# First attention: contexts and output weights as fp16 pairs, a token-major sum over heads, and values from fp16 pairs

## The chip, the cores and the metric

The kernel runs on one core of a Trainium2 chip. The metric is the device time of one execution in microseconds (us); lower is better. TensorE (PE) multiplies, and loads its weights on a path of its own (PEld); VectorE (DVE), ScalarE (ACT) and GpSimd (POOL) do the element-wise work; SyncE (SP) issues most DMAs.

## The reference

The input is x, 2048 tokens of 128 features. Two blocks follow each other; each normalises x, takes an attention s and a feed-forward g of the normalised tokens, and adds their product:

```
xn = _layernorm(x);  s = _L0_attn_ref(xn, ...);  g = _silu(_L0_ffn_ref(xn, ...));  x = x + s * g
xn = _layernorm(x);  s = _L1_attn_ref(xn, ...);  g = _silu(_L1_ffn_ref(xn, ...));  x = x + s * g
```

The change lies in the attention of the first block, with 16 heads of 64 features over all 2048 tokens:

```
Q, K, V = (x @ W.T + b).reshape(B, N, 16, 64)          # W, b: Wq, bq, and so on
scores = einsum('bnhd,bmhd->bhnm', Q, K) * (SCALE * adaptive_scale)[None, :, None, None]
attn = einsum('bhnm,bmhd->bnhd', softmax(scores), V).reshape(B, N, 1024)
y = x + (attn @ Wo.T + bo)
return (y - mean(y)) / sqrt(var(y) + 1e-5) * gamma + beta
```

The feed-forward of the first block is itself a small attention and eight experts of 512; the second block has an attention in groups of 256 tokens and eight experts of 256 with a shared one.

## The kernel before

The program runs in stages: load and normalise with the first block's feed-forward (`gate_of_first_block`), the first attention (`attention_of_first_block`), the end of the first block (`end_of_first_block`), the second block.

**Values.** The first attention starts with a stretch numbered head -1. `unit_of_values` computes the values of a tile of 128 tokens and of half the heads: 512 columns, from fp32 activations `xnT` and fp32 weights `wv`, and a bias by a matmul of `all_ones` with `v_bias`, whose two rows are the fp32r rounding and its remainder. ScalarE and GpSimd split each result into an fp16 high and low half in `values`. The same stretch has the projections of heads 0 and 1 and the maxima of head 0.

**A head.** Then each of 16 heads has 64 steps: 4 blocks of 512 queries, and in each 16 tiles of 128 keys. One step k issues, in this order on TensorE: the scores (two fp16 matmuls of 512 columns, `k_stack` against `q_stack` and `k_low` against `q_row`), then the job of this step if it has one, a projection if it has one, the matmuls of a row maximum if it has one, and then the value matmuls of four steps earlier (LAG 4): twelve of 64 or 65 columns, from the upper half of `prob`, from `prob_low`, and the two halves of the values, into one of two context banks. ScalarE takes the exponential of the scores into `prob` (fp32), and GpSimd makes `prob_low`, the fp32 value less its upper half. `prob` and `prob_low` have PBUF = 7 buffers.

**Score banks.** Scores have two PSUM banks, taken in turn. A job uses a bank of this rotation too (`SHARED_USES`): whoever comes next in the order gets the other bank, and must wait (`shared_bank_free`) until the exponential, or the job's reader, has emptied it two uses earlier.

**Maxima.** Softmax subtracts a row maximum that is computed ahead, for the next head. `MAX_AT` places 16 maxima per head, in each block of 16 steps at 8, 11, 15 and 18, counted from the block's start. A maximum is four matmuls of 512 columns into four banks, and one VectorE reduction of 2048 elements (`reduce_max` in `maximum`); the next maximum's matmuls wait for this reduction.

**Projections.** One per block, at step 5 of it (`PROJ_AT`), for the head after the next: three fp16 matmuls of 512 columns. ScalarE writes the fp32 result `kq32` and one step later the rounded `k_stack`; at the step after that VectorE's `low` (L1022) subtracts the two and writes `q_stack`; DMAs on SP move the halves about.

**Contexts.** At step 6 of a block (`CONTEXTS_AT`) VectorE's `contexts` takes the finished block before: a reciprocal (L993), and a product (L997) into the fp32 buffer `contexts`, which holds two heads side by side.

**Jobs.** N transposes the maxima into a row (all heads, steps 8 and 40). After each pair of heads, for each block of 512 tokens: T transposes the pair's contexts (four fp32 transposes), ScalarE copies them to `contextsT` (L925), and W, four steps later, multiplies them with the pair's output weights `wo` (one fp32 matmul of 512 columns); VectorE adds the result to the sum `yT`, features on the partitions, one step later (L1004). Of the four sets T and W of a pair three stand in the odd head, from steps 25, 41 and 57, and the fourth at steps 9 and 13 of the even head that follows.

**Weights.** At step 62 of a head `weights` (L1009 to L1015) splits the projection weights of the head after the next two.

**End.** `end_of_first_block` transposes `yT` to tokens on the partitions (16 fp32 transposes, four copies by ScalarE), normalises it, multiplies by the gate and adds. Its VectorE part starts with `places`, which waits for tables that GpSimd makes.

## Time and profile before

| | |
|---|---|
| time, median of 3 runs | 1780.32 us (1779.81 to 1780.67) |
| the profiled execution | 1780.57 us |
| its span | 1778.8 us, mean granted TensorE clock 0.950 |
| busy in the span | PE 1552.5 us (87%), POOL 1332.9 (75%), DVE 1104.6 (62%), ACT 1044.9 (59%) |

The stages, with busy times in us and the granted TensorE clock, as a table of four stretches of the trace has them:

| stretch, us | what | PE | DVE | ACT | POOL | clock |
|---|---|---|---|---|---|---|
| 0 to 300 | norm and feed-forward of the first block | 228.3 | 232.8 | 185.0 | 125.0 | 0.91 |
| 300 to 383 | values, first projections and maxima | 57.4 | 44.3 | 47.5 | 43.6 | 0.89 |
| 383 to 1490 | 16 heads of 64 steps | 1081.5 | 694.0 | 698.9 | 1049.5 | 1.00 |
| 1490 to 1779 | end of the first block, second block | 185.3 | 133.6 | 113.6 | 114.7 | 0.83 |

A granted clock of 1.00 is 2.4 GHz. A timeline row gives the start in us from the start of the span, the busy time in us, the engine, the line of the kernel, the operation, output and inputs by name, their shapes (partitions x elements) and types, how many instructions the row joins, and in brackets the idle time of the engine just before and what ended it. A head takes about 70 us in the third stretch; heads 1 and 5, for example, start at 450 and 730 us.

### The profile page before, as it was taken

The page shows a single profiled execution, that of the slowest core. Times are in us where ns is not written, and L with a number is a line of the kernel's source. Part 1 is how long each engine was busy: PE and PEld are TensorE (multiplying, and loading weights), DVE is VectorE, ACT ScalarE, POOL GpSimd, SP SyncE. Part 2 cuts the span into 40 slices and gives each one's busy share as a digit, 9 for nine tenths or more (in the row PEclk, how much of TensorE's full clock was granted, in tenths as well). Part 3 has the DMA queues.
Part 4 walks back from the last instruction along what each step waited for, and adds up shares of the span by engine and source line. Part 5 has one row for each costly group of instructions (what it writes and reads, how often), then busy time and mean ns, then how long its engine had stood idle before and what let it go on. Part 6 is the DMA issues. An engine that isn't in the chain of part 4 may idle for free. (4 is left out here: it accounts for less than half of the span.)

```text
span 1778.8 us, 45199 instructions
## 1 busy us (share of the span) xinstructions
PE 1552.5 (87%) x18021; PEld 931.6 (52%) x18021; DVE 1104.6 (62%) x1301; ACT 1044.9 (59%) x1820; POOL 1332.9 (75%) x1275
## 2 busy tenths in 40 slices
PE   4788894879999999999999999999999996578772
PEld 2566672335555555555555555555555553434552
DVE  6488897566666666666766766666766612762334
ACT  2477773756666666666666666666666663257431
POOL 2155653569999999999999999999999996183143
PEclk8699997989999999999999999999999997689997
DMA  1111200110001101010100001000100002123002
GB/s 61 49 51 69 70 25 17 46 25 20 23 20 25 26 18 26 19 25 19 26 23 21 23 20 28 18 24 20 25 17 18 3 2 89 51 73 89 13 31 89
DMA packets 54477, 59.43 MB, mean 33 GB/s; under 512 B 12017, under 2 KB 47481, under 8 KB 53114
## 3 DMA queue, kind: packets, MB, share of 16 engines
q1 hardware_dynamic: 51970, 51.83, 10.3%
q0 software_dynamic: 2304, 4.76, 0.8%
q8 instruction: 144, 2.36, 0.6%
q14 instruction: 59, 0.48, 0.1%
HBM read 25.93 MB, written 8.53 MB: 19 GB/s over the span
## 5 line engine op out<-in xcount | busy, mean ns | idle before, releaser
L984 POOL TENSOR_TENSOR prob_low<-prob 128x512 f16<-128x512 f32 x1024 | 1049.5, 1054 | 64.6 <-ACT prob L944 52.1
L944 ACT ACTIVATE prob<-ps 128x512 f32<-128x512 f32 x1024 | 605.1, 598 | 398.6 <-PE ps L862 397.3
L1027 DVE TENSOR_REDUCE top<-ps 128x1 f32<-128x2048 f32 x256 | 586.0, 2289 | 219.3 <-PE ps L888 219.2
L808 PEld LDWEIGHTS ps<-values,prob 128*128 128x128 bf16 x4096 | 383.6, 97 | 211.5 <-POOL prob_low L984 71.5
L808 PE MATMUL ps<-values,prob 128*128 128x65 f16 x4096 | 485.1, 194 | 2.2 <-POOL prob_low L984 1.6
L810 PE MATMUL ps<-values,prob 128*128 128x64 f16 x4096 | 482.4, 195 | 0.0
L811 PE MATMUL ps<-values,prob_low 128*128 128x65 f16 x4096 | 479.8, 192 | 0.0
L810 PEld LDWEIGHTS ps<-values,prob 128*128 128x128 bf16 x4096 | 384.7, 98 | 92.1 <-issue 10.6
L862 PE MATMUL ps<-q_row,k_low 65*128 65x512 f16 x1024 | 391.5, 382 | 0.0
L861 PE MATMUL ps<-q_stack,k_stack 128*128 128x512 f16 x1024 | 388.9, 380 | 1.3 <-ACT prob L944 1.2
L811 PEld LDWEIGHTS ps<-values,prob_low 128*128 128x128 f16 x4096 | 384.0, 99 | 0.0
L490 POOL TENSOR_TENSOR f_hidden<-f_hidden,f_weight 128x512 f32<-128x512 f32 x64 | 98.2, 1538 | 117.7 <-ACT f_hidden L472 117.7
L887 PE MATMUL ps<-k_stack,q_row 64*128 64x512 f16 x512 | 155.0, 383 | 26.6 <-DVE top L1027 24.5
L1022 DVE TENSOR_TENSOR q_stack<-kq,k_stack 128x512 f16<-128x512 f32 x64 | 73.4, 1147 | 154.0 <-ACT k_stack L935 154.0
L888 PE MATMUL ps<-k_stack,q_upper 64*128 64x512 f16 x512 | 155.1, 383 | 0.0
L533 DVE TENSOR_TENSOR f_hidden_lo<-f_hidden,f_hidden_hi 128x512 fp32r<-128x512 f32 x128 | 130.3, 1057 | 0.0
L472 ACT ACTIVATE f_hidden<-ps,f_b 128x512 f32<-128x512 f32 x128 | 88.0, 688 | 42.2 <-PE ps L403 40.3
L1734 POOL DMA_INDIRECT chosen<-f_y_sorted,f_rows x40 | 38.7, 969 | 94.7 <-DVE f_y_sorted L1706 88.3
L861 PEld LDWEIGHTS ps<-q_stack,k_stack 128*128 128x128 f16 x1024 | 99.0, 97 | 4.6 <-ACT prob L944 3.2
L862 PEld LDWEIGHTS ps<-q_row,k_low 65*128 65x128 f16 x1024 | 99.3, 97 | 0.6 <-issue 0.6
L887 PEld LDWEIGHTS ps<-k_stack,q_row 64*128 64x128 f16 x512 | 28.4, 94 | 130.3 <-DVE top L1027 71.3
L463 ACT ACTIVATE f_hidden_hi<-f_hidden 128x512 fp32r<-128x512 f32 x128 | 79.8, 624 | 10.5 <-POOL f_hidden L490 10.5
(309 smaller groups left out, 2071.9 us busy)
## 6 DMA issues: line engine op xcount, KB each, us to landing
f_weight<-combine SPq DMA_DIRECT2D x8, 1024.0 KB, 4.8
f_w_raw<-in_f_w SPq DMA_DIRECT2D x16, 256.0 KB, 2.8
q_row<-k_stack SPq DMA_DIRECT2D x64, 64.0 KB, 2.0
q_upper<-k_stack SPq DMA_DIRECT2D x64, 64.0 KB, 2.1
k_low<-q_stack SPq DMA_DIRECT2D x64, 64.0 KB, 2.0
k_stack<-k_stack SPq DMA_DIRECT2D x64, 64.0 KB, 1.9
q_stack<-q_row SPq DMA_DIRECT2D x64, 64.0 KB, 1.9
yT<-in_f_w SPq DMA_DIRECT2D x9, 384.0 KB, 3.1
```

Of the source, the lines that this page charges most:

```text
L490: eng.tensor_tensor(blk(hr, k % SLOTS), blk(hr, k % SLOTS), blk(cb[half], k // FT0), ALU.mult).then_inc(weighted[k % 2], 1)
L533: dve.tensor_tensor(blk(h_lo, k), blk(hr, k), blk(h_hi, k).bitcast(F32), ALU.subtract).then_inc(h_low, 1)
L808: pe.matmul(o, buf(prob_high, j), v[:, 0:OW], start=(mt == 0 and j == 0), stop=False, skip_group_check=True)
L810: pe.matmul(o[:, 0:HD], buf(prob_high, j), v[:, OW:VW], start=False, stop=False, skip_group_check=True)
L811: mm = pe.matmul(o, buf(prob_low, j), v[:, 0:OW], start=False, stop=(mt == NT - 1), skip_group_check=True)
L861: pe.matmul(unit_bank(u), k_stack[s][:, m], blk(q_stack[s], nb), start=True, stop=False)
L862: pe.matmul(unit_bank(u), k_low[s][0:HD + 1, m], blk(q_row[s], nb)[0:HD + 1, :], start=False, stop=True).then_inc(scored, 1)
L887: pe.matmul(bank(M_BANK + mb), q_row[s][0:HD, q], blk(k_stack[s], mb)[0:HD, :], start=True, stop=True)
L888: mm = pe.matmul(bank(M_BANK + mb + 1), q_upper[s][HD:P, q], blk(k_stack[s], mb + 1)[HD:P, :], start=True, stop=True)
L944: act.activation(blk(prob, u % PBUF), unit_bank(u), ACT.Exp).then_inc(exp_done, 1)
L984: pool.tensor_tensor(blk(prob_low, u % PBUF), blk(prob, u % PBUF), blk(prob_high, u % PBUF), ALU.subtract).then_inc(low_done, 1)
L1027: dve.reduce_max(top[:, at:at + 1], ps[:, M_BANK:M_BANK + NB, :].rearrange("p b w -> p (b w)"), AX_X).then_inc(max_taken, 1)
```

## The change

- **Values.** `wv` is split by VectorE, ahead of the first head's weights, into an fp16 pair `wv_part` (cast, then subtraction; 128x1024 each), which lies in the space of `prob_low`. A unit of values is now four fp16 matmuls: high by high, high by low, low by high, and the bias, which is an fp16 pair too.
- **Contexts.** The product goes to an fp32 scratch `context32` of 256 elements; a cast and a subtraction by VectorE make the fp16 halves `context[0]` and `context[1]`, in the space of the fp32 buffer.
- **Output weights.** `split_wo` at step 21 of each odd head makes the fp16 pair `wo_part` of 64 times the weights (two VectorE operations of 128x128). SP loads the next pair's weights once the split of this pair is done, no longer after its last W.
- **Jobs.** T becomes T0 and T1, each four fp16 transposes (128x128) of one half and a copy by ScalarE into `contextT`. W comes one step later than before and is twelve fp16 matmuls of 128 columns with the contexts as weights, so its result has tokens on the partitions. VectorE adds 1/64 of it to the sum, in one operation.
- **The sum** is token-major from the start: `yT` holds the normalised tokens (written there by the first stage in place of a buffer of its own), plus the bias as a row (VectorE, at the last step of head -1). The 16 transposes and four copies at the end of the block go.
- `ident16`, the fp16 identity, is made at the start. Some buffers move or share space.

```diff
     if h % 2 and 0 < h < H:
         for n in range(NB - 1):
-            jobs[16 * n + 25] = ("T", h // 2, n)
-            jobs[16 * n + 29] = ("W", h // 2, n)
+            jobs[16 * n + 25] = ("T0", h // 2, n)
+            jobs[16 * n + 28] = ("T1", h // 2, n)
+            jobs[16 * n + 30] = ("W", h // 2, n)
...
-                    sp.wait_ge(job_ready, JOB["W", h // 2 - 1, NB - 1] + 1)
+                    sp.wait_ge(wo_split, h // 2 * 2)
                     load_wo(h // 2)
...
-                elif kind == "T":
+                elif kind in ("T0", "T1"):
                     pe.wait_ge(ctx_ready, (2 * i + 1) * NB + n + 1)
+                    turned = out.bitcast(F16)
                     for t in range(TPB):
-                        mm = pe.transpose(out[:, t * P:(t + 1) * P],
-                                          ctxt[:, (n * TPB + t) * P:(n * TPB + t + 1) * P], ident[:, :])
+                        mm = pe.transpose(turned[:, t * P:(t + 1) * P],
+                                          context[kind == "T1"][:, (n * TPB + t) * P:(n * TPB + t + 1) * P], K.ident16[:, :])
                     mm.then_inc(job_ready, 1)
                 else:
-                    pe.wait_ge(job_done, JOB["T", i, n] + 1)
-                    pe.wait_ge(wo_loaded, i * 16 + 16)
-                    pe.matmul(out, wo[:, :], ctxT[:, :], start=True, stop=True).then_inc(job_ready, 1)
+                    pe.wait_ge(job_done, JOB["T1", i, n] + 1)
+                    pe.wait_ge(wo_split, i * 2 + 2)
+                    for t in range(TPB):
+                        c, o = slice(t * P, (t + 1) * P), out[:, t * D:(t + 1) * D]
+                        pe.matmul(o, contextT[0][:, c], wo_part[0][:, :], start=True, stop=False)
+                        pe.matmul(o, contextT[0][:, c], wo_part[1][:, :], start=False, stop=False)
+                        mm = pe.matmul(o, contextT[1][:, c], wo_part[0][:, :], start=False, stop=True)
+                    mm.then_inc(job_ready, 1)
...
-                pe.matmul(out, xnT[:, t * P:(t + 1) * P], blk(wv, half), start=True, stop=False)
+                x_high, x_low = K.xn_high[:, t * P:(t + 1) * P], K.xn_low[:, t * P:(t + 1) * P]
+                pe.matmul(out, x_high, blk(wv_part[0], half), start=True, stop=False)
+                pe.matmul(out, x_high, blk(wv_part[1], half), start=False, stop=False)
+                pe.matmul(out, x_low, blk(wv_part[0], half), start=False, stop=False)
                 pe.matmul(out, all_ones[:, :], blk(v_bias, half), start=False, stop=True).then_inc(v_mm, 1)
...
                 dve.wait_ge(o_rz_ready, h * NB + nb + 1)
-                dve.tensor_tensor(dst, done[:, :, 0:HD], each(rz[:, :], HD), ALU.mult).then_inc(ctx_ready, 1)
+                dve.tensor_tensor(whole, done[:, :, 0:HD], each(rz[:, :], HD), ALU.mult).then_inc(ctx_step, 1)
+                dve.wait_ge(ctx_step, (h * NB + nb) * 2 + 1)
+                dve.tensor_copy(high, whole).then_inc(ctx_step, 1)
+                dve.wait_ge(ctx_step, (h * NB + nb) * 2 + 2)
+                dve.tensor_tensor(low, whole, high, ALU.subtract).then_inc(ctx_ready, 1)
+
+            def split_wo(i):
+                dve.wait_ge(wo_loaded, i * 16 + 16)
+                dve.tensor_scalar(wo_part[0][:, :], wo[:, :], WO_SCALE, None, ALU.mult).then_inc(wo_split, 1)
+                dve.wait_ge(wo_split, i * 2 + 1)
+                dve.scalar_tensor_tensor(out=wo_part[1][:, :], in0=wo[:, :], scalar=WO_SCALE, in1=wo_part[0][:, :],
+                                         op0=ALU.mult, op1=ALU.subtract).then_inc(wo_split, 1)
...
-                    dve.tensor_tensor(blk(yT, n), blk(yT, n), job_bank(j), ALU.add).then_inc(job_done, 1)
+                    dve.scalar_tensor_tensor(out=blk(yT, n), in0=job_bank(j), scalar=1.0 / WO_SCALE, in1=blk(yT, n),
+                                         op0=ALU.mult, op1=ALU.add).then_inc(job_done, 1)
...
+            dve.tensor_copy(wv_part[0], wv).then_inc(v_bias_step, 1)
+            dve.wait_ge(v_bias_step, 3)
+            dve.tensor_tensor(wv_part[1], wv, wv_part[0], ALU.subtract).then_inc(v_bias_step, 1)
             weights(0)
...
                     if h < 0 and k == STEPS - 1:
-                        dve.tensor_scalar(yT[:, :], xnT[:, :], K.col(C_BO), None, ALU.add).then_inc(y_started, 1)
+                        tiles = yT[:, :].rearrange("p (t d) -> p t d", d=D)
+                        dve.tensor_tensor(tiles, tiles, spread(K.row("bo"), NT), ALU.add).then_inc(y_started, 1)
                         dve.wait_ge(y_started, 1)
+                    if h % 2 and h > 0 and k == WO_AT:
+                        split_wo(h // 2)
```

VectorE's order in the second block of an odd head (steps 18 to 32), before. L1027 is a maximum, L1022 the split of a projection, L1004 the addition of a product to the sum:

```order
L1027 TENSOR_REDUCE top<-ps 128x1 x4
L993 RECIPROCAL o_rz0<-ps 128x4
L997 TENSOR_TENSOR contexts<-ps,o_rz0 128x4x64
L1022 TENSOR_TENSOR q_stack1<-kq32_1,k_stack1 128x512
L1027 TENSOR_REDUCE top<-ps 128x1 x2
L1004 TENSOR_TENSOR yT<-yT,ps 128x512
```

The same place after the change, where the lines are L1061, L1056 and L1037:

```order
L1061 TENSOR_REDUCE top<-ps 128x1 x4
L1027 TENSOR_SCALAR a0_wo_part0<-a0_wo 128x128
L1029 SCALAR_TENSOR_TENSOR a0_wo_part1<-a0_wo,a0_wo_part0 128x128
L1014 RECIPROCAL o_rz0<-ps 128x4
L1019 TENSOR_TENSOR context32<-ps,o_rz0 128x256
L1021 CAST contexts<-context32 128x4x64
L1023 TENSOR_TENSOR contexts<-context32,contexts 128x4x64
L1056 TENSOR_TENSOR q_stack1<-kq32_1,k_stack1 128x512
L1061 TENSOR_REDUCE top<-ps 128x1 x2
L1037 SCALAR_TENSOR_TENSOR yT<-ps,yT 128x512
```

Ahead of the split of the projection (L1056, before L1022) stand four operations more; in the other blocks it is the cast and the subtraction of the contexts alone.

VectorE at step 62 of an odd head, before:

```order
L1027 TENSOR_REDUCE top<-ps 128x1 x2
L1004 TENSOR_TENSOR yT<-yT,ps 128x512
L1009 CAST w_high0<-w_kq0 128x128
L1010 TENSOR_SCALAR kq_cols0<-head_cols0 128x1
L1013 TENSOR_TENSOR w_low0<-w_kq0,w_high0 128x128
L1015 TENSOR_TENSOR kq_cols0<-head_cols0,kq_cols0 128x1
L1027 TENSOR_REDUCE top<-ps 128x1 x2
```

And after:

```order
L1061 TENSOR_REDUCE top<-ps 128x1 x2
L1043 CAST w_high0<-w_kq0 128x128
L1044 TENSOR_SCALAR kq_cols0<-head_cols0 128x1
L1047 TENSOR_TENSOR w_low0<-w_kq0,w_high0 128x128
L1049 TENSOR_TENSOR kq_cols0<-head_cols0,kq_cols0 128x1
L1037 SCALAR_TENSOR_TENSOR yT<-ps,yT 128x512
L1061 TENSOR_REDUCE top<-ps 128x1 x2
```

The addition to the sum has moved behind the weights of the next head.

ScalarE in the same odd head, from the split of the projection of its second block to the next projection, before:

```order
L935 ACTIVATE k_stack0<-ps,kq_cols1 128x512
L944 ACTIVATE prob<-ps 128x512 x3
L925 ACTIVATE contextsT<-ps 128x512
L944 ACTIVATE prob<-ps 128x512 x12
L931 ACTIVATE kq32_0<-ps,kq_cols1 128x512
```

And after:

```order
L956 ACTIVATE k_stack0<-ps,kq_cols1 128x512
L965 ACTIVATE prob<-ps 128x512 x3
L946 ACTIVATE contextT0<-ps 128x512
L965 ACTIVATE prob<-ps 128x512 x3
L946 ACTIVATE contextT1<-ps 128x512
L965 ACTIVATE prob<-ps 128x512 x9
L952 ACTIVATE kq32_0<-ps,kq_cols1 128x512
```

One copy between exponentials has become two, three exponentials apart.

## Rows read from the trace of the kernel before

**Rows 1.** Waits of TensorE, 383 to 1490 us: waiter, releaser; total us, times, longest.

```profile
PE ps L887 <- DVE top L1027: 16.4, 13, 1.7
...
PE ps L808 <- POOL prob_low L984: 1.6, 4, 0.5
```

**Rows 2.** Timeline of TensorE, an odd head (head 5), first score matmuls of five steps.

```profile
756.98 0.38 PE L861 MATMUL ps<-q_stack,k_stack 128*128 128x512 f16 x1
...
758.26 0.39 PE L861 MATMUL ps<-q_stack,k_stack 128*128 128x512 f16 x1
...
761.34 0.38 PE L861 MATMUL ps<-q_stack,k_stack 128*128 128x512 f16 x1
...
763.14 0.38 PE L861 MATMUL ps<-q_stack,k_stack 128*128 128x512 f16 x1
...
763.95 0.38 PE L861 MATMUL ps<-q_stack,k_stack 128*128 128x512 f16 x1
```

**Rows 3.** Timeline of ScalarE, the exponential of the step with the transposes.

```profile
757.61 0.60 ACT L944 ACTIVATE prob<-ps 128x512 f32<-128x512 f32 x1 [0.82 <-PE ps L862]
```

**Rows 4.** Timeline of TensorE, second block: first and last of twelve fp16 matmuls.

```profile
1659.98 0.23 PE L1605 MATMUL ps<-f_x_sorted,f_w_high 128*128 128x128 f16 x1 [1.69 <-ACT f_x_sorted L1658]
...
1660.85 0.22 PE L1607 MATMUL ps<-f_x_sorted,f_w_low 128*128 128x128 f16 x1
```

**Rows 5.** Timeline of VectorE, head 5, around the context of its second block.

```profile
740.57 2.29 DVE L1027 TENSOR_REDUCE top<-ps 128x1 f32<-128x2048 f32 x1 [0.40 <-PE ps L888]
...
750.55 2.29 DVE L1027 TENSOR_REDUCE top<-ps 128x1 f32<-128x2048 f32 x1 [0.76 <-PE ps L888]
...
752.96 0.42 DVE L997 TENSOR_TENSOR contexts<-ps,o_rz 128x256 f32<-128x256 f32 x1
755.85 0.96 DVE L1022 TENSOR_TENSOR q_stack<-kq,k_stack 128x512 f16<-128x512 f32 x1 [2.46 <-ACT k_stack L935]
```

**Rows 6.** Timeline of GpSimd: the same place, and the last run of 112 joined.

```profile
755.23 1.04 POOL L984 TENSOR_TENSOR prob_low<-prob 128x512 f16<-128x512 f32 x1
756.38 1.33 POOL L984 TENSOR_TENSOR prob_low<-prob 128x512 f16<-128x512 f32 x1
...
1377.36 111.86 POOL L984 TENSOR_TENSOR prob_low<-prob 128x512 f16<-128x512 f32 x112 [0.22 <-ACT prob L944]
```

**Rows 7.** Timeline of VectorE, the weights at step 62 of heads 2 and 5.

```profile
588.30 0.82 DVE L1009 CAST w_high<-w_kq 128x128 f16<-128x128 f32 x1
...
589.15 1.03 DVE L1013 TENSOR_TENSOR w_low<-w_kq,w_high 128x128 f16<-128x128 f32 x1
...
799.36 0.37 DVE L1009 CAST w_high<-w_kq 128x128 f16<-128x128 f32 x1
```

**Rows 8.** Timeline of VectorE and GpSimd, step 39 of heads 4 and 6.

```profile
703.68 3.25 DVE L1022 TENSOR_TENSOR q_stack<-kq,k_stack 128x512 f16<-128x512 f32 x1 [2.47 <-ACT k_stack L935]
...
711.41 1.04 POOL L984 TENSOR_TENSOR prob_low<-prob 128x512 f16<-128x512 f32 x1 [1.59 <-ACT prob L944]
...
843.63 1.20 DVE L1022 TENSOR_TENSOR q_stack<-kq,k_stack 128x512 f16<-128x512 f32 x1 [2.47 <-ACT k_stack L935]
```

**Rows 9.** Timeline of VectorE, the start of the first attention.

```profile
306.77 0.95 DVE L1032 CAST v_bias<-contexts 1x1024 fp32r<-1x1024 f32 x1 [6.96 <-DMA contexts<-in_a_wv]
307.76 1.21 DVE L1034 TENSOR_TENSOR v_bias_low<-contexts,v_bias 1x1024 fp32r<-1x1024 f32 x1
308.90 0.21 DVE L1009 CAST w_high<-w_kq 128x128 f16<-128x128 f32 x1
...
332.31 2.29 DVE L1027 TENSOR_REDUCE top<-ps 128x1 f32<-128x2048 f32 x1 [0.70 <-PE ps L888]
```

**Rows 10.** Timelines of VectorE and TensorE, the end of the first attention.

```profile
1490.07 0.42 DVE L997 TENSOR_TENSOR contexts<-ps,o_rz 128x256 f32<-128x256 f32 x1
...
1492.38 2.05 PE L833 MATMUL ps<-contextsT,a_wo 128*128 128x512 f32 x2 [0.73 <-issue]
...
1501.62 0.38 DVE L1102 TENSOR_REDUCE places_same<-ident 128x8 f32<-128x128 f32 x1 [6.47 <-POOL places_steps L1093]
```

72 lines of the change are left out of this document (39 added, 33 removed).

## The prediction

> **What bounds the kernel now.** I read the views in this order: page parts 1 and 2 for the stages, the waits of TensorE, then the timelines of one head, engine by engine. The first attention fills 383 to 1490 us: 16 heads of 64 steps; a step is two score matmuls of 512 columns, one exponential, one low half on GpSimd and twelve value matmuls of 65 columns. GpSimd looks like the bound (one low half each 0.999 us, 111.86 us for 112 [rows 6]), but in this whole stretch TensorE waited 16.4 us for the maxima of VectorE and only 1.6 us for GpSimd [rows 1]. So up to the middle of head 14 the end is set by TensorE's own work and by the chain that takes the maxima; only the last 112 low halves run without a gap and set the end themselves [rows 6]. A plain step takes TensorE 0.81 us (763.14 to 763.95) [rows 2]. 512 columns at 2.4 GHz (granted clock 1.00 in these heads) are 0.213 us, so the twelve value matmuls take 0.38, 0.032 each for 65 columns: 0.027 of columns and 0.005 on top.
>
> **Part 1, start of the attention: +1.9 us.** VectorE splits the value bias, then makes the first head's weights at 308.90; TensorE's first projection waits for them [rows 9]. The change puts a 128x1024 cast and a 128x1024 subtraction ahead. The subtraction costs 1.21 as the one of the bias; the cast 0.5 to 0.95 (the bias cast took 0.95 beside memsets), I take 0.65. Bounds 1.6 and 2.2. The value matmuls shrink from five passes of 512 columns to four, but the stage runs at the pace of the maxima (reduction 2.29, idle 0.70 for TensorE's four matmuls [rows 9]): nothing gained. The new bias row addition of 2048 elements meets GpSimd's first low halves, in a place where GpSimd still has gaps: 0, at most 1.
>
> **Part 2, transposes and product: +6.2 us.** Before, the step with the four transposes takes 1.28 (756.98 to 758.26) and the one with the product 1.80 (761.34 to 763.14), so one set adds 0.47 + 0.99 = 1.46 to TensorE [rows 2]. Now two steps have four fp16 transposes each and one has twelve 128-column products. By columns alone that is 2 x 4 x 0.058 + 12 x 0.058 = 1.16, a gain of 0.30. But a job takes a turn in the pair of score banks, so the next scores need the bank of the step's own exponential: that ran 757.61 to 758.21 [rows 3], and the next scores started at 758.26. The 1.28 is set by this, not by the transposes. So each of the two transpose steps still costs 0.47. The product can start 0.47 after its step's scores start (the same rule, for the step before), takes 0.70, and the value matmuls 0.38: 1.55, or 0.74 more than 0.81. Set: 0.47 + 0.47 + 0.74 = 1.68 against 1.46, **+0.22**. There are 32 sets; three in head 15 lie under GpSimd and one is the tail, so 28 x 0.22 = 6.2. Bounds: -0.30 x 28 = -8.4 if the bank does not bind; fp16 matmuls of 128 columns late in the kernel follow each other by 0.87 / 11 = 0.079 [rows 4], which gives +13. I take 0.058 since the value matmuls with their weight loads keep that overhead at full clock.
>
> **Part 3, contexts on VectorE.** Each of 64 contexts gets a cast and a subtraction of 256 elements, both from SBUF. What such an operation costs beside a busy GpSimd is in the rows: the split of the keys (L1022, 512 elements) starts at 755.85, GpSimd's operation ends at 756.27, the split ends 0.54 later at 756.81, and GpSimd's next one ends at 757.71 instead of 757.27, 0.44 late [rows 5, 6]. Small ones fare the same: 0.82 for a cast and 1.03 for a subtraction of 128 elements, one GpSimd operation each [rows 7], while alone the cast takes 0.21 [rows 9]. The Trainium skill's page "SBUF — State Buffer", section "Who interferes with whom", says that the pair is an exclusive lock, which the operation that comes second gets only after the first has finished; these rows agree, but the same subtraction once took 3.25 us across three GpSimd operations [rows 8], which the rule does not allow for. So I work with: each waits for the running GpSimd operation, then runs 0.15 (cast) or 0.27 (subtraction).
> In place (head 5, step 22): the context product ends at 753.38 [rows 5]; the cast gets the port at 754.23 and ends at 754.38; the subtraction gets it at 755.28 and ends at 755.56, before L1022 arrives at 755.85. VectorE's idle 2.46 covers both. But GpSimd is late by about 0.2, so L1022 ends at 757.00, not 756.81; where GpSimd had a gap, +0.1. I take 0.15. The next reduction follows L1022 without idle, and TensorE's next maxima wait for it, so this passes on. In the blocks where another job delays TensorE first the reduction is idle 0.40 [rows 5], which hides it: 56 splits, 28 with that cover, 7 counted below, 21 x 0.15 = **3.2**. In the last stretch, set by GpSimd, 7 contexts delay it by 0.23 each (half of 0.44, and the cast little): **+1.6**.
>
> **Part 4, the split of the output weights: +8.7 us.** In odd heads step 21 has two more, ahead of the contexts. The reduction ends at 752.84; first one to 753.31, second to 754.38, context product to 755.05, cast to 755.43, subtraction to 756.61, L1022 to 758.05: 1.24 after 756.81 [rows 5, 6]. No cover there: 7 x 1.24 = 8.7. Bounds 0 (none waits for the port: all end by 754.8) and 16. Also in odd heads up to 11 the next head's weights now come before the product's addition (the order of step 62), out of the gap that the product left on GpSimd (there the cast took 0.37 [rows 7]): the reduction after it 0.36 late, 6 x 0.36 = **2.2**, bounds 0 and 6.
>
> **Part 5, what goes away: -9.5 us.** In heads 0, 2, 4, 8, 10 and 12 L1022 at step 39 takes 3.25 us and GpSimd is then idle 1.59 for lack of scores; in head 6 it arrives 0.05 earlier against GpSimd's operation and takes 1.20 [rows 8]. The new operations move that phase: GpSimd's boundaries near it come at 703.62 and 704.62, L1022 arrives at 703.68 and ends at about 705.2, which the cover of 0.40 hides. 6 x 1.59 = 9.5. Bounds 0 and 9.5.
>
> **Part 6, the end: +0.6 us.** After the last low half the context path is serial: cast and subtraction +0.7 (the product of the same size takes 0.42), a second transpose and copy +0.3, and twelve products at the low clock 12 x 0.11 against 2.05 [rows 10], -0.4. Taking the 16 transposes and four copies out of the next block gains nothing: VectorE there waits 6.47 us for GpSimd's tables, until 1501.62 [rows 10], and starts its statistics after that in any case.
>
> **Sum** against the profiled execution's 1780.57: +1.9 + 6.2 + 3.2 + 1.6 + 8.7 + 2.2 - 9.5 + 0.6 = +14.9, so 1795 us; the median of before, 1780.32, is the same within 0.02%.
>
> **Rivals.** *The port is lost (slower still).* With GpSimd late by 0.2, its next low half is ready when L1022 asks, so there is no gap of 0.11 as at 756.27 to 756.38 [rows 6]. If GpSimd then keeps the port once more, L1022 ends 1.19 late: 21 blocks x 1.19 and 21 with cover x 0.8 make 42 in place of 3.2: 1833 us. Rows 8 speak for it, 1.03 in rows 7 against. *The long waits stay*: 1795 + 9.5 = 1804. *No queue in odd heads*, part 4 near 0: 1785. *Faster*: the transpose steps are bound by columns and not by the bank (part 2 -8.4), and parts 3 and 4 hide in VectorE's idle 2.46: 1795 - 14.6 - 3.2 - 8.7 = 1768. The trace's 0.05 us between exponential and scores speaks against it; it decides the case if a step with transposes takes 1.05. *No effect at all*, since each part lies under GpSimd: 1780; only 1.6 us of waits speak for that [rows 1].
> The page's rule alone (each locked operation stops GpSimd for its whole length) is a rival when GpSimd is the bound: 63 x 0.42 = 26 us, 1807 with nothing else; I give it 0.05, as the waits of rows 1 show no such bound.
>
> **Chances.** Forecast (1787 to 1802) 0.45, port lost 0.16, long waits stay 0.11, odd heads free 0.07, page's rule 0.05, faster 0.11, no effect 0.05. A measurement of this kernel can tell about 0.2%, 3.6 us. Faster 0.12, same 0.08, slower 0.80. The range reaches into the two outer cases, 1770 to 1833, and leaves out some 0.15.
>
> **What would show it.** Steps of 1.28 at both transpose jobs and about 1.55 at the product; casts and subtractions of contexts near 0.8 to 1.2 us each; L1022 in odd heads starting right after VectorE's queue; its longest below 2 us; TensorE's waits for the maxima changed from 16.4 by the terms of parts 3 to 5; the statistics after the attention still released by GpSimd. Wrong if L1022's median is near 2 (port lost), or if transpose steps take 1.05.

## The result, and the profile after

| | before | changed |
|---|---|---|
| median | 1780.43 us, 5 runs (1779.81 to 1781.49) | 1788.88 us, 5 runs (1787.34 to 1793.60) |
| ratio | | 1.0053, 95% interval 1.0036 to 1.0069 |
| profiled execution | 1780.57 us | 1787.34 us, span 1785.6, granted clock 0.950 |

The kernel became 8.5 us slower, 6.8 us in the profiled executions. A second set of six executions of the changed kernel (e12 below) gave 1788.82 us and the ratio 1.0053 again (1.0040 to 1.0067). Forecast were 1795 us and a range of 1770 to 1833.

The waits of TensorE in the 16 heads, changed kernel (compare [rows 1]):

```profile
PE ps L908 <- DVE top L1061: 14.7, 22, 1.0
PE ps L835 <- ACT prob L965: 6.5, 28, 0.2
PE ps L820 <- POOL prob_low L1005: 2.0, 6, 0.5
```

The sum is about what it was, but there are 22 waits where 13 were, and the longest is 1.0 us, not 1.7: something long went, and many short ones came. Where, the first score matmul of each step shows: both kernels have 1024 of them in the same order, so the difference of their starts, step by step, is the shift of the changed kernel. Between heads of one kind it repeats within 0.08 us:

| length of a head, us | before | changed | steps at which the shift jumps |
|---|---|---|---|
| 5 (all odd ones from 1 to 13 alike) | 71.08 | 72.46 | +0.70 by step 28; +0.21 in each of three sets of jobs |
| 4 (2, 8, 10 and 12 alike) | 68.80 | 67.88 | +0.21 for the set; +0.08 by step 28; -1.72 by step 44; +0.52 by step 60 |
| 6 | 67.20 | 67.92 | +0.21 for the set; +0.47 by step 60 |
| 14, and 15 to its last low half | 63.73, 66.56 | 64.25, 67.93 | GpSimd's stretch |

**The jobs.** Timeline of TensorE in the changed kernel, head 5, first score matmuls: of step 25 (T0) and the next, step 28 (T1) and the next, step 30 (product) and the next; compare [rows 2]:

```profile
757.66 0.38 PE L882 MATMUL ps<-q_stack,k_stack 128*128 128x512 f16 x1
758.95 0.39 PE L882 MATMUL ps<-q_stack,k_stack 128*128 128x512 f16 x1
...
761.91 0.38 PE L882 MATMUL ps<-q_stack,k_stack 128*128 128x512 f16 x1
763.20 0.39 PE L882 MATMUL ps<-q_stack,k_stack 128*128 128x512 f16 x1
764.01 0.38 PE L882 MATMUL ps<-q_stack,k_stack 128*128 128x512 f16 x1
765.54 0.38 PE L882 MATMUL ps<-q_stack,k_stack 128*128 128x512 f16 x1
```

1.29, 1.29 and 1.53 us; a set adds 0.48 + 0.48 + 0.72 = 1.68 to three plain steps, as forecast.

**VectorE's queue in an odd head.** Timeline of VectorE, the same head, where [rows 5] were:

```profile
753.44 0.56 DVE L1027 TENSOR_SCALAR a_wo_part<-a_wo 128x128 f16<-128x128 f32 x1
754.03 1.03 DVE L1029 SCALAR_TENSOR_TENSOR a_wo_part<-a_wo,a_wo_part 128x128 f16<-128x128 f32 x1
754.99 0.17 DVE L1014 RECIPROCAL o_rz<-ps 128x4 f32<-128x4 f32 x1
755.19 0.42 DVE L1019 TENSOR_TENSOR context<-ps,o_rz 128x256 f32<-128x256 f32 x1
755.65 0.47 DVE L1021 CAST contexts<-context 128x256 f16<-128x256 f32 x1
756.15 1.14 DVE L1023 TENSOR_TENSOR contexts<-context,contexts 128x256 f16<-128x256 f32 x1
757.21 1.52 DVE L1056 TENSOR_TENSOR q_stack<-kq,k_stack 128x512 f16<-128x512 f32 x1
758.66 2.28 DVE L1061 TENSOR_REDUCE top<-ps 128x1 f32<-128x2048 f32 x1
```

The same reduction in the kernel before:

```profile
756.74 2.28 DVE L1027 TENSOR_REDUCE top<-ps 128x1 f32<-128x2048 f32 x1
```

Counted from the head's start (730.09 and 730.74 us) the reduction starts 1.27 us later than before, but the scores are only 0.70 late at step 28.

**Even heads.** VectorE and GpSimd, changed kernel, head 4, steps 54 to 56:

```profile
720.12 1.15 DVE L1023 TENSOR_TENSOR contexts<-context,contexts 128x256 f16<-128x256 f32 x1
722.18 1.52 DVE L1056 TENSOR_TENSOR q_stack<-kq,k_stack 128x512 f16<-128x512 f32 x1 [0.92 <-ACT k_stack L956]
...
722.12 1.03 POOL L1005 TENSOR_TENSOR prob_low<-prob 128x512 f16<-128x512 f32 x1
```

GpSimd began 0.06 us before L1056 came, so L1056 waited for a whole operation and took 1.52 us. Before, the split of this step took 0.96:

```profile
722.05 0.96 DVE L1022 TENSOR_TENSOR q_stack<-kq,k_stack 128x512 f16<-128x512 f32 x1 [2.46 <-ACT k_stack L935]
```

And the long splits of step 39 are gone. All 64 splits, changed kernel and then before (min, median and max in ns):

```profile
L1056 DVE TENSOR_TENSOR q_stack<-kq,k_stack x64: 691/1082/1526, 314.5 to 1354.7; 128x512 f16<-128x512 f32 x64
```
```profile
L1022 DVE TENSOR_TENSOR q_stack<-kq,k_stack x64: 691/962/3248, 312.5 to 1349.4; 128x512 f16<-128x512 f32 x64
```

**Start and end.** VectorE, changed kernel (compare [rows 9, 10]); the last two rows are the end, the last addition and the statistics' first operation:

```profile
309.03 0.67 DVE L1069 CAST prob_low<-contexts 128x1024 f16<-128x1024 f32 x1
309.73 1.23 DVE L1071 TENSOR_TENSOR prob_low<-contexts,prob_low 128x1024 f16<-128x1024 f32 x1
310.88 0.22 DVE L1043 CAST w_high<-w_kq 128x128 f16<-128x128 f32 x1
...
1501.77 0.69 DVE L1037 SCALAR_TENSOR_TENSOR yT<-ps,yT 128x512 f32<-128x512 f32 x1 [3.10 <-PE ps L850]
1508.93 0.38 DVE L1142 TENSOR_REDUCE places_same<-ident 128x8 f32<-128x128 f32 x1 [6.47 <-POOL places_steps L1133]
```

The weights of the first head are 1.98 us later. The statistics after the attention still wait 6.47 us for GpSimd's tables, to the digit as before. GpSimd starts on these tables 0.28 us after the last addition in both kernels, so the path to that addition still counts. The addition before:

```profile
1494.46 0.69 DVE L1004 TENSOR_TENSOR yT<-yT,ps 128x512 f32<-128x512 f32 x1 [3.97 <-PE ps L833]
```

From the end of the last low half to the end of this addition it was 5.93 us before and is 5.86 now.

### The profile page after: what moved, and what is told of

Its sections match the earlier page's. It is cut to its first block and busy times, and to the rows that moved or that the text cites. A ratio compares the mean times of both kernels' runs of the same rounds, so it can differ in the third digit from the quotient of the medians.

```text
span 1785.6 us, 46333 instructions
## 1 busy us (share of the span) xinstructions
PE 1540.3 (86%) x18485; PEld 931.9 (52%) x18485; DVE 1242.1 (70%) x1447; ACT 1057.3 (59%) x1848; POOL 1352.7 (76%) x1275
## 3 DMA queue, kind: packets, MB, share of 16 engines
q1 hardware_dynamic: 51970, 51.89, 10.3%
## 5 line engine op out<-in xcount | busy, mean ns | idle before, releaser
L1005 POOL TENSOR_TENSOR prob_low<-prob 128x512 f16<-128x512 f32 x1024 | 1069.1, 1073 | 51.4 <-ACT prob L965 48.7
L1061 DVE TENSOR_REDUCE top<-ps 128x1 f32<-128x2048 f32 x256 | 586.0, 2289 | 182.3 <-PE ps L909 182.1
L1056 DVE TENSOR_TENSOR q_stack<-kq,k_stack 128x512 f16<-128x512 f32 x64 | 75.7, 1183 | 43.5 <-ACT k_stack L956 43.5
```

The costliest lines, as they stand in the source:

```text
L1005: pool.tensor_tensor(blk(prob_low, u % PBUF), blk(prob, u % PBUF), blk(prob_high, u % PBUF), ALU.subtract).then_inc(low_done, 1)
L1061: dve.reduce_max(top[:, at:at + 1], ps[:, M_BANK:M_BANK + NB, :].rearrange("p b w -> p (b w)"), AX_X).then_inc(max_taken, 1)
```

## The experiments

Time is stated as the ratio to runs of the kernel before on the same chip. "Shift" is the difference of score starts, as above. Shifts are exact to some 0.03 us; whole times are not: the first head starts anywhere between 380.0 and 383.6 us in the fourteen traces, with like code ahead of it, and executions of one kernel differ by 5 us and more. Where the two disagree, the shifts carry the verdict.

### e1: one small copy ahead of the split of step 39, in the kernel before

```diff
                 dve.wait_ge(proj_done, f * NB + n + 1)
+                if n == 2 and f >= 2 and f % 2 == 0:
+                    dve.tensor_copy(spare[:, 0:1], k_stack[s][:, n * BLK:n * BLK + 1])
                 dve.tensor_tensor(blk(q_stack[s], n), kq32[n % 2][:, :], blk(k_stack[s], n), ALU.subtract).then_inc(split, 1)
```

> The kernel before with one thing more: ahead of the split L1022 at step 39 of the even heads VectorE copies one column of 128 values (some 0.1 us). In the kernel before this split arrives 0.33 us after the start of GpSimd's operation and takes 3.25 us in six heads; in head 6 it arrives 0.38 after that start and takes 1.20. Theory A, the arrival time decides: with the copy it arrives at 0.4 to 0.45 and takes about 1.2, in all six heads; the scores that were 1.6 to 1.7 us late there are not, so the time falls by 6 x 1.7 = 10 us, to about 1770 (1768 to 1773). Theory B, the 3.25 us come from what stands around it in the program (the same three GpSimd operations are ready in any case): still 3.25 us, 1780 (1779 to 1782). If A holds, the gain of 10 us that the changed kernel shows at this place has nothing to do with the fp16 pairs.

1780.9 us, ratio 1.000 (0.9988 to 1.0012). VectorE, head 4:

```profile
706.60 0.16 DVE L1024 COPY spare<-k_stack 128x1 f16<-128x1 f16 x1 [2.47 <-ACT k_stack L936]
706.67 3.18 DVE L1025 TENSOR_TENSOR q_stack<-kq,k_stack 128x512 f16<-128x512 f32 x1
```

Theory A fell: the split came 0.07 us later and all seven took 3.15 to 3.18 us, head 6's too.

### e2: part 3 alone

```diff
+                dve.wait_ge(ctx_ready, h * NB + nb + 1)
+                dve.tensor_copy(high, dst).then_inc(spare_step, 1)
+                dve.wait_ge(spare_step, (h * NB + nb) * 2 + 1)
+                dve.tensor_tensor(low, dst, high, ALU.subtract).then_inc(spare_step, 1)
```

> The kernel before with part 3 of the prediction alone: each of the 64 contexts is also cast to an fp16 half and subtracted from it (256 elements each, into buffers that nobody reads); the contexts, jobs and sum stay as they are. Theory A (phases): the six long splits at step 39 go (-10.4 us, as in the changed kernel), the split at step 55 of even heads ends 0.5 us later (+3.6), GpSimd's last stretch is 0.2 late for each context (+1.5): 1775 (1773 to 1778), faster than before with more work in it. Theory B (lengths only): each locked subtraction holds GpSimd and through it the others, the long splits stay: 21 x 0.15 + 1.6 = +5, 1785. Theory C (GpSimd is the bound): 63 x 0.42 = +26, 1807.

1778.2 us (1773.1 to 1782.9), ratio 0.9988 (0.9973 to 1.0002): by whole times no gain is shown, and the median lies just above theory A's 1773 to 1778. The profiled execution (1775.3 us, span 1773.6) is one of the shorter ones. By its shifts theory A holds at each place: -1.72 by step 44 in six heads, +0.47 to +0.53 by step 60 in seven, odd heads at most 0.08 longer, heads 14 and 15 together 1.7; from the start of head 0 to the last low half the kernel takes 3.95 us less than before. The long split takes 1.53 us now (VectorE, head 4, step 39):

```profile
700.91 1.14 DVE L1005 TENSOR_TENSOR spare_low<-contexts,spare_high 128x256 f16<-128x256 f32 x1
702.97 1.53 DVE L1030 TENSOR_TENSOR q_stack<-kq,k_stack 128x512 f16<-128x512 f32 x1 [0.92 <-ACT k_stack L938]
```

So in this execution the pairs of the contexts more than pay for themselves: they remove the long waits by a shift in time, not by doing less. The longer executions of this version were not traced.

### e3: the split of the output weights at step 12

```diff
-WO_AT = 21
+WO_AT = 12
```

> The changed kernel with the split of the output weights at step 12 of the odd heads in place of step 21: between the maxima of steps 11 and 15, where VectorE is idle for 1.57 us. The two operations take 0.56 and 1.03 us. Theory A (it costs by the queue ahead of L1056 at step 23): the 0.69 us at steps 24 to 28 of seven odd heads go, 4.8 us, and nothing comes for them: 1784 against 1788.9 for the changed kernel. Theory B (the lock costs wherever it is taken): the 0.69 us come again at steps 12 to 16, 1789. Of the changed kernel's profiled 1787.3 theory A makes 1782.5.

1783.5 us, ratio 1.0022 (1.0010 to 1.0035). Against the changed kernel the shift jumps by -0.70, -0.71, -0.70, -0.73, -0.69, -0.70, -0.68 by step 28 of the seven odd heads, and nowhere else: 4.9 us, theory A. The two operations cost as much as ever, in another place (VectorE, head 5):

```profile
744.99 0.49 DVE L1027 TENSOR_SCALAR a_wo_part<-a_wo 128x128 f16<-128x128 f32 x1
745.52 1.03 DVE L1029 SCALAR_TENSOR_TENSOR a_wo_part<-a_wo,a_wo_part 128x128 f16<-128x128 f32 x1
```

### e4: both halves transposed in one job

```diff
-            jobs[16 * n + 25] = ("T0", h // 2, n)
-            jobs[16 * n + 28] = ("T1", h // 2, n)
+            jobs[16 * n + 25] = ("T", h // 2, n)
...
-                    for t in range(TPB):
+                    for t in range(2 * TPB):
```

> The changed kernel with T0 and T1 as one job at T0's place: eight fp16 transposes into one bank, one copy of 1024 elements by ScalarE; the product stays where it is. Theory A (a transpose step costs 0.47 us by the bank and the exponential, whatever stands in it): one such step of each of 28 sets goes, -0.47; the copy takes about 0.43 longer, so the scores two steps on wait for their bank until 0.11 later: -0.36 a set, -10 us, 1779 (1776 to 1783) against 1788.9. Theory B (the transposes themselves cost): eight transposes take what two times four did, 1788 to 1790. Theory C: the longer copy holds up the exponentials and GpSimd starves: 1795 or more.

1781.8 us, ratio 1.0013 (1.0000 to 1.0027). The shift against the changed kernel is -0.48 at each step that had T1, theory A, less 0.10 a set for the longer copy. At the ends of six heads 0.57 comes back, where the scores wait for the bank that VectorE's addition, now behind the weights, frees late. The bank rule shows in TensorE's first scores of steps 25, 26 and 27, and ScalarE's copy:

```profile
756.29 0.38 PE L881 MATMUL ps<-q_stack,k_stack 128*128 128x512 f16 x1
757.58 0.39 PE L881 MATMUL ps<-q_stack,k_stack 128*128 128x512 f16 x1
758.49 0.39 PE L881 MATMUL ps<-q_stack,k_stack 128*128 128x512 f16 x1
```
```profile
757.42 1.02 ACT L945 ACTIVATE contextT<-ps 128x1024 f16<-128x1024 f16 x1
```

With eight transposes the step is 1.29 us long, as with four; the next one is 0.91 us in place of 0.81. Heads 1 to 14 are 7.9 us shorter in sum, without the stall of head 14, which is what follows. VectorE and then GpSimd, head 14:

```profile
1411.41 9.17 DVE L1020 CAST contexts<-context 128x256 f16<-128x256 f32 x1
```
```profile
1407.41 13.02 POOL L1004 TENSOR_TENSOR prob_low<-prob 128x512 f16<-128x512 f32 x13
1426.67 1.04 POOL L1004 TENSOR_TENSOR prob_low<-prob 128x512 f16<-128x512 f32 x1 [6.24 <-PE ps L822]
```

A cast that took 0.33 us elsewhere waited while GpSimd ended one operation and did eight more, until GpSimd had no more work; the scores were then 9.5 us late. The twelve executions fall apart into 1779.3 to 1782.0 (eight) and 1785.9 to 1789.6 (four); the traced one is of the upper group.

### e5 and e9: GpSimd, or the request, a little later

e5, in the kernel before:

```diff
+                if u // STEPS % 2 == 0 and u % STEPS == 37:
+                    pool.memset(spare[:, :], 0.0)
```

> The kernel before with one thing more: ahead of its low half of step 37 in each even head GpSimd sets 8 columns to zero (some 0.1 to 0.2 us). Reason: in the kernel before and in e1 all 13 splits at step 39 that took 3.15 to 3.25 us have one thing in common: the exponential that GpSimd's next low half needs ended 0.22 to 0.26 us before GpSimd's running operation did; in head 6, where it was 0.20, the split took 1.20, and wherever it was 0.3 or more (all contexts, and the splits of e2 and of the changed kernel) it took its turn after the running operation. Theory A (this coincidence lets GpSimd keep the shared port): with GpSimd 0.1 to 0.2 later it is 0.35 to 0.45, the split takes 1.2 to 1.5, each of six heads is 1.6 shorter as head 6 is: 1770 (1769 to 1774). Theory B (a split at this place always waits until GpSimd runs out of work): 3.2 us again, 1780.

1781.2 us, ratio 1.0012 (1.0003 to 1.0021). GpSimd was only 0.03 to 0.04 us later, so the 0.35 to 0.45 us that theory A asked for never came about and it stays untested here: six splits took 3.25 to 3.29, one (head 2) 1.28.

e9 has e1's copy five times, of one column each:

```diff
+                    for c in range(5):
+                        dve.tensor_copy(spare[:, c:c + 1], k_stack[s][:, n * BLK + c:n * BLK + c + 1])
```

> The kernel before with five one-column copies by VectorE, not one (e1), ahead of the split L1022 at step 39 of the even heads. e1's one copy delayed the split by 0.07 us, so it now arrives some 0.65 us after the start of GpSimd's operation. So far, with GpSimd's next operation ready in time, requests of VectorE that came 0.29 to 0.44 us after that start were passed over by three GpSimd operations in 19 of 21 splits, while none of 240 that came at 0.05 to 0.23 and none of 90 that came at 0.5 to 0.9 were. Theory A (it is the moment of the request): at 0.65 the split takes its turn after the running operation and ends where a 1.20 us one does; six heads are 1.6 to 1.7 us shorter: 1770 (1768 to 1773), 10 us faster with 28 useless instructions more. Theory B (a split whose GpSimd successor is ready only 0.25 us before it must start is passed over whenever it asks): 2.9 us, 1780.

1780.6 us, ratio 0.9998 (0.9989 to 1.0007). The split asked 0.65 us after GpSimd's start, and six of seven took 2.93:

```profile
705.00 0.40 DVE L1025 COPY spare<-k_stack 128x1 f16<-128x1 f16 x5 [2.47 <-ACT k_stack L936]
705.32 2.93 DVE L1026 TENSOR_TENSOR q_stack<-kq,k_stack 128x512 f16<-128x512 f32 x1
```

The moment of the request doesn't decide. What goes with the long splits, all traces together say; here the kernel before, at head 6's short split (ScalarE's exponential of step 39, GpSimd's low half of step 38):

```profile
843.49 0.60 ACT L944 ACTIVATE prob<-ps 128x512 f32<-128x512 f32 x1
```
```profile
843.25 1.03 POOL L984 TENSOR_TENSOR prob_low<-prob 128x512 f16<-128x512 f32 x1
```

The exponential ends about 0.20 us before the low half; in the heads with long splits it is 0.24. Over all fourteen traces, 784 splits of 512 columns:

```
exponential of the next low half ends,             splits   passed over
before the running low half of GpSimd ends
under 0.09 us, or after it                            554        0
0.09 to 0.22 us                                        49        0
0.223 to 0.289 us                                      32       31
0.30 to 0.48 us                                        18        0
over 0.48 us                                          131        0
```

The bounds are drawn from these same traces, and 31 of the 32 splits between 0.223 and 0.289 stand at step 39 of an even head (the other is e10's in head 0). Of VectorE's other operations with all operands in SBUF only one-column copies of e1 and e9 came in that stretch, 36 of them, and none took over 0.16 us; no cast or subtraction of contexts came there.

### e6 and e7: the three repairs together, and a high half from PSUM

e6 has e3's and e4's edits and the product two steps earlier:

```diff
-            jobs[16 * n + 30] = ("W", h // 2, n)
+            jobs[16 * n + 28] = ("W", h // 2, n)
...
-        jobs[14] = ("W", h // 2 - 1, NB - 1)
+        jobs[12] = ("W", h // 2 - 1, NB - 1)
```

> The changed kernel with three edits: T0 and T1 as one job (as in e4), the product two steps earlier (steps 12, 28, 44, 60), so that VectorE's addition comes ahead of the next head's weights, and the split of the output weights at step 12 (as in e3). If the effects add up: -4.9 for the split (e3), 28 x 0.47 = -13.2 for the transpose steps (e4 showed it at each), and none of the 0.57 us that the scores after the product waited in e4 for the addition behind the weights. From the changed kernel's 1788.9 that makes 1770.8 (1768 to 1775), 9.5 us below the kernel before. Rival: as in e4, a cast or a subtraction of VectorE loses the port to GpSimd for several operations in one of the heads, in a part of the executions, 7 to 9 us each: median 1774 to 1779 with a wide spread.

1783.4 us, ratio 1.0019 (1.0010 to 1.0028): no sum of e3 and e4. e3's 0.70 is there seven times, but of e4's gain in a set (0.48 less 0.10) only 0.03 is left: at step 28 VectorE is in a reduction and adds late, and the scores wait for the bank (VectorE, head 5; then TensorE's waits):

```profile
759.44 2.29 DVE L1060 TENSOR_REDUCE top<-ps 128x1 f32<-128x2048 f32 x1 [1.11 <-PE ps L908]
761.65 0.68 DVE L1036 SCALAR_TENSOR_TENSOR yT<-ps,yT 128x512 f32<-128x512 f32 x1
```
```profile
PE ps L881 <- DVE yT L1036: 6.6, 28, 0.2
```

In head 15 of the profiled execution, the longest of the eleven, a cast took 8.81 us.

e7 is e6 with this:

```diff
-                dve.tensor_copy(high, whole).then_inc(ctx_step, 1)
+                dve.tensor_tensor(high, done[:, :, 0:HD], each(rz[:, :], HD), ALU.mult).then_inc(ctx_step, 1)
```

> e6 with one edit more: the high half of a context is a second product of the PSUM bank, written as fp16, in place of the cast of the fp32 scratch. A product from PSUM took 0.42 us beside a busy GpSimd, the cast 0.33 to 1.16 and once 9.17. Theory A (only operations with all operands in SBUF ask for the shared port): no context waits for the port but with its subtraction, the split of the projection starts up to 0.5 us earlier, one way of losing the port is gone: 0 to 3 us below e6, and a narrower spread. Theory B (the product from PSUM shares the port too): it takes 0.9 to 1.2 us as the cast does, same time as e6.

1792.3 us, ratio 1.0072 (1.0058 to 1.0085). The high half from PSUM takes 0.41 us and doesn't wait, so theory A is right on the port and wrong on the time: two subtractions were passed over, in head 14 for 8.34 us and in head 15 for

```profile
1437.88 17.32 DVE L1021 TENSOR_TENSOR contexts<-context,contexts 128x256 f16<-128x256 f32 x1
```

### e8: the values as before

```diff
-                pe.matmul(out, x_high, blk(wv_part[0], half), start=True, stop=False)
-                pe.matmul(out, x_high, blk(wv_part[1], half), start=False, stop=False)
-                pe.matmul(out, x_low, blk(wv_part[0], half), start=False, stop=False)
+                pe.matmul(out, xnT[:, t * P:(t + 1) * P], blk(wv, half), start=True, stop=False)
```

> The changed kernel with the values as before (one fp32 matmul and the fp32r bias; VectorE splits no value weights): part 1 of the prediction undone alone. The prediction had +1.9 for it. The two traces say otherwise: the first weights are 1.98 us later, but three maxima that follow a split in this stretch wait 0.45 us less (0.9 in all by head 0), and TensorE's clock rises before the first value matmuls end, 0.66 more. So theory A: head 0 starts 1 us earlier than in the changed kernel, its step 6 comes as late, and the time is 0.2 to 0.6 us below the changed kernel's. Theory B (the prediction): all of head 0 and the end 1.9 us earlier.

One execution, 1788.55 us. Head 0 starts 0.18 us earlier than in the changed kernel's profiled execution, where theory A asked for 1 and theory B for 1.9, and head 1 starts 0.13 us later. One trace can't say more: the two of the changed kernel differ by 2.5 us at head 0. It gives theory B no support. The maximum behind a split in this stretch waits 0.55 us for TensorE again, as before the change; in the changed kernel it doesn't wait. Of the 1.98 us by which the value weights' split delays the start, the shorter value matmuls give back 0.9.

### e10 and e11: no context operation with all operands in SBUF, and the best version

```diff
-                dve.tensor_tensor(low, whole, high, ALU.subtract).then_inc(ctx_ready, 1)
+                for t in range(TPB):
+                    last = dve.scalar_tensor_tensor(out=low[:, t, :], in0=done[:, t, 0:HD], scalar=rz[:, t:t + 1],
+                                                    in1=high[:, t, :], op0=ALU.mult, op1=ALU.subtract)
```

> The changed kernel with contexts in which no VectorE operation has all its operands in SBUF: the fp16 high half is the product of the PSUM bank, the low half four operations of 64 columns, PSUM times reciprocal less the high half (in e7 the first of these took about 0.42 us and did not wait). What should go of the changed kernel's terms: the 0.51 us after step 55 of seven even heads (3.6), GpSimd's 0.2 a context in heads 14 and 15 (1.5), part of the 0.69 at the split of the output weights (up to 2 of 4.8). What may come back: in e2 the cast and subtraction alone took the six long splits at step 39 away, because they made GpSimd 0.25 us later there; without them GpSimd is as in the kernel before. Theory A (that is what it hangs on): the long splits are back, +10.4, the time is 1788.9 - 3.6 - 1.5 - 1 + 10.4 = 1793. Theory B (they depend on something else of the change): 1783.

1796.3 us, ratio 1.0084 (1.0069 to 1.0099). As in e7, the high half is a product of the PSUM bank. Theory A, and more. The long splits are back in five heads (+1.72 each, head 4 below), the 0.51 us by step 60 is gone, and the 0.70 at the output weights too. But a split in head 0 took 6.27 us (the scores were 7.1 us late for it), and in head 15 the first half of the output weights 22.28, which made them 7.7 us late:

```profile
711.62 3.25 DVE L1055 TENSOR_TENSOR q_stack<-kq,k_stack 128x512 f16<-128x512 f32 x1 [1.57 <-ACT k_stack L955]
...
1441.28 22.28 DVE L1026 TENSOR_SCALAR a_wo_part<-a_wo 128x128 f16<-128x128 f32 x1
```

> e10 with T0 and T1 as one job at T0's place (the product stays two steps behind, as in e4), the split of the output weights at step 28 of the even head, and the split of the projection weights at step 12 of odd and 44 of even heads, out of the way of the addition to the sum at step 63. From e10: 28 x 0.47 = -13.2 for the transpose steps (e4 had this at each, and lost 0.57 at six heads behind the weights, which should not come here), and -3.5 to -4.9 for the split of the output weights (e3: 4.9). If the long splits at step 39 are back as theory A of e10 says: 1793 - 13.2 - 4 = 1776, 4 us below the kernel before. If they are not: 1766. Rival: a split of weights at its new place is passed over by GpSimd and holds up the maxima, 2 us or more in each head it happens in: 1785 and above.

e11 has e10's contexts, e4's one job for both transposes, and this:

```diff
-WO_AT = 21
+WO_AT = 28
...
-                    if h % 2 and h > 0 and k == WO_AT:
+                    if h % 2 == 0 and k == WO_AT:
...
-                    if h + 3 < H and k == STEPS - 2:
+                    if h + 3 < H and k == (STEPS - 2 if h < 0 else 12 if h % 2 else 44):
```

1774.3 us (1769.5 to 1778.4), ratio 0.9967 (0.9952 to 0.9982): faster than the kernel before and 14.5 us below the changed one, but 8 us above the 1766 expected for the case without long splits. In the profiled execution (1771.5 us) no VectorE request is passed over: the exponentials of step 39 end 0.204 to 0.215 us before GpSimd's operation, just short of the bad stretch. The four longer executions (1776.4 to 1778.4) were not traced. The moved splits of the projection weights gain nothing in sum: against the changed kernel the shift is -1.03 us at step 3 of seven odd heads, +0.74 at step 19 of six of them and +0.73 at step 51 of seven even ones. TensorE's waits for the maxima:

```profile
PE ps L906 <- DVE top L1059: 8.7, 13, 0.7
```

### e12: the changed kernel again

> The changed kernel itself once more, for its spread: its first five executions took 1787.3 to 1793.6 us, the profiled one was the shortest, and its trace has no request of VectorE that GpSimd passed over. In e4, e6, e7 and e10 one such request in head 14 or 15 (8 to 22 us long) made the profiled execution 5 to 9 us longer. Theory A (the upper executions of the changed kernel are the ones with such a request in the last heads, where GpSimd always has the next operation ready): executions fall into 1785 to 1789 and 1791 to 1796, and if the profiled one is above 1790 its trace has a VectorE operation of over 5 us in head 14 or 15, or at step 23 of head 0; if it is below, none. Theory B (the spread comes from the stretch before 380 us, whose length differs by 1 to 2 us between traces of like kernels): one continuous spread of 1786 to 1791 with no such operation in a long one.

1788.8 us (1787.2 to 1793.9). The profiled execution took 1789.6; from head 1 to head 15 its shift against the first trace stays between 3.75 and 3.77 us, and no VectorE operation is long. The 3.75 us stand ahead of head 1: 2.5 ahead of head 0, and 1.2 in head 0, where TensorE's granted clock rose later. Behind the attention 1.6 come back, so the whole times differ by 2.2. From e12 and then the first trace, two stretches each: start and end, length, busy time of PE, PEld, DVE, ACT and POOL, then the granted clock:

```profile
390.60:392.60 2.00, 2.00 (x14) 0.95 (x13) 0.47 (x1) 1.08 (x2) 2.00 (x3) 0.50 0.03 8
392.60:394.60 2.00, 2.00 (x28) 1.42 (x27) 0.00 (x0) 0.98 (x3) 1.49 (x2) 0.69 0.00 0
```
```profile
386.00:388.00 2.00, 2.00 (x13) 0.82 (x12) 1.74 (x1) 0.60 (x1) 2.00 (x3) 0.54 0.00 0
388.00:390.00 2.00, 2.00 (x30) 1.15 (x27) 0.55 (x1) 1.70 (x3) 2.00 (x3) 1.00 0.03 8
```

Counted from the head's start, TensorE stays at the level of 1.2 GHz (0.50) from 383.6 us to about 393.8 in e12 (by the mean of 0.69), and from 381.1 to about 387.8 in the first trace (0.54): 10 us against 7. That speaks for theory B in this execution. Its range of 1786 to 1791 did not hold, as one execution took 1793.9, and the topmost ones were not traced.

## Why the prediction was right or wrong

The direction and the range held, the size was too large: 14.9 forecast, 8.5 measured (6.8 in the profiled pair). The range, 10 us faster to 53 slower, was so wide that its holding says little. Term by term, from the shifts of that pair:

| term | forecast | found |
|---|---|---|
| start and values | +1.9 | +0.4, by step 8 of head 0 |
| jobs | +6.2 | +5.9 (28 x 0.21) |
| L1022 later | +3.2 | +4.5 |
| GpSimd's tail | +1.6 | +1.7 |
| split of the output weights | +8.7 | +4.9 (7 x 0.70) |
| order of the weights | +2.2 | 0 |
| long splits gone | -9.5 | -10.3 (6 x 1.72) |
| end, after the last low half | +0.6 | -0.6, of it -0.1 up to the last addition |
| sum | +14.9 | +6.5, of 6.8 |

**Jobs: held.** The transpose steps are bound by bank and exponential (e4: eight transposes take the step of four), and a product starts when its bank is free. Its twelve matmuls follow each other by 0.057 us, near the 0.058 taken, not by the 0.079 of [rows 4].

**The step that failed most** is "No cover there: 7 x 1.24" of part 4. The queue was sized well: VectorE's reduction was 1.27 us late. But TensorE meets T0 at step 25 of an odd head, which holds its next maxima back: in head 5 before, their matmuls at step 27 started 0.59 us after the reduction's end, while a start that waits for the reduction comes 0.06 after it. So about 0.53 was covered, and only 0.70 came through. That cover was in [rows 2]: the same job that part 3 counted as cover in other blocks. e3 settles the size. "The reduction after it 0.36 late" failed in the same way, with the product of step 62 as cover: behind weights and addition VectorE is still idle for 0.54 us, waiting for TensorE; e4, which takes half a microsecond of TensorE's work away in each set, makes it a wait of 0.57.

**L1022** cost 0.15 in no place as forecast: 0.51 by step 60 of seven even heads (3.5), 0.50 by step 28 of head 0, and 0.06 to 0.08 by step 28 of the six other even ones. The forecast had it end 0.15 us later in each block; at step 55 it came 0.06 us after GpSimd's next start and not in its idle moment, and waited for a whole operation. The sum is near, the places are not: that is luck.

**The start.** The weights were 1.98 us late, as forecast (1.9). "Nothing gained" was wrong: two maxima behind a split in this stretch wait 0.45 us less for TensorE, whose value matmuls are shorter, 0.9 in all. Another 0.66 came at steps 5 and 6 of head 0, where the clock rises; that is no more than chance gives, as the two traces of the changed kernel differ there by 1.6 us (e12).

**The end.** Part 6 has a slip: 12 x 0.11 is 1.3 us, which against 2.05 is -0.7, not -0.4, so that its terms give +0.3. Found were +0.66 to the first product (forecast +1.0) and -0.73 from there to the addition, -0.07 in all. The other 0.5 us by which the changed kernel is shorter stand behind the addition, where its two traces differ by 1.75 from each other; they can't be put down to the change.

**The long splits** went as forecast, and e2 shows that the pairs alone remove them. The stretch of 0.223 to 0.289 us (e9) tells them apart better than part 5's 0.05 us in arrival did. It is an observation over all traces, not a cause shown; no experiment moved that time alone by a set amount and back.

**Rivals.** "The port is lost" was priced at each split with 1.19 us; that did not happen. A worse form did in e4, e6, e7 and e10, five times in head 14 or 15 and once in head 0: 6 to 22 us at one stroke. The Trainium skill (SBUF — State Buffer, "Who interferes with whom") says that whoever issues second blocks until the first is through; here a request made during one GpSimd operation was passed over by 2 to 22 more. All but 31 of the 784 splits and five other operations had their turn behind the running one, as the rule has it; for those that did not, the measurement decides. "The long waits stay" (1804) came in e10, in five heads and at its price, 1.72 us each; e10's 1796 is no test of the 1804, since other terms are gone there and two larger stalls stand in it.

## What to carry to other kernels

A wait's price is read at the instruction that it delays last: list what stands on the bounding engine until then (here a job at step 25), and subtract it. Two engines that share a port are a matter of phase: an edit elsewhere can remove or make a wait of 2 us or of 20, so test parts alone and compare step by step (e3 and e4 gained 4.9 and 7.9 us in their heads, e6 with both, and the product moved, 5.7). Where GpSimd always has its next operation ready, operations of VectorE with a PSUM operand are the safe ones in these traces; that a kernel with these alone there never stalls was not shown.

## What the runs showed of the hardware

- GpSimd kept the port from a waiting VectorE in 31 of 32 splits in which its next operation became ready 0.223 to 0.289 us before the running one ended, and in none of 752 others.
- In heads 14 and 15, where that operation was ready 1.0 to 2.3 us before, two casts, two subtractions and a product by a constant took 8.34 to 22.28 us, until GpSimd ran dry. What sets this off stays open: hundreds of like operations were not passed over.
- VectorE operations with one operand in PSUM took the same time beside a busy GpSimd as beside an idle one: 0.41 to 0.42 us for 256 elements (0.42 in [rows 10]). Four of 64 took 0.86 beside a busy one.
- ScalarE copies 1024 fp16 elements from PSUM in 1.02 us, 512 in 0.59.
